# Generating per-sequence adapter weights: from a stage of its own to five pieces inside each feed-forward tile

## The chip, the cores and the metric

The kernel runs on one core of one Trainium2 chip. The metric is the device time of one execution in microseconds (us), over one launch. The engines of the core are TensorE (PE in the rows below, with its weight loads as PEld), VectorE (DVE), ScalarE (ACT), GpSimd (POOL) and SyncE (SP, which issues most of the transfers). Each engine runs its own list of instructions in order and waits on semaphores for the others.

## What is computed

Thirty-two sequences `x` of 128 tokens by 512 features pass through four conditioned layers. Each sequence has a condition vector of 128 numbers. The layers are cut here to what matters.

```python
# L0: layer norm, with a tanh of a linear map of the condition added
# L1: gated feed-forward with a quantized down projection
u = h @ up_w.T;  val, gate = split(u)          # up_w 4096 x 512
h = val * gelu(gate);  y = quant(h) @ ternary(down_w).T;  x = y + x
# L2: an adapter whose weights are generated from the condition
dWd = ((h_lang @ Wdd.T + bdd) * 0.1).reshape(B, 128, 512)   # Wdd: 65536 x 128
dWu = ((h_lang @ Wdu.T + bdu) * 0.1).reshape(B, 512, 128)   # Wdu: 65536 x 128
x = x + relu(x @ (Wd + dWd).T + bd) @ (Wu + dWu).T + bu
# L3: attention, then a gated feed-forward, both scaled by the condition
```

The generator is the pair `Wdd`, `Wdu`: 131,072 rows of 128 numbers, 64 MB in float32, of which every row is multiplied with the 32 condition vectors. Its result, `gen_dram`, is 32 x 128 x 1024 numbers (16 MB).

## The kernel before

The work is four stages, one after another, each written as one list of instructions per engine.

**`prepare`** (lines 187 to 431) streams the generator. `gen_t` is read in 64 chunks of 1 MB into a ring of eight buffers (`load`, L250). For each chunk TensorE runs 16 float32 matmuls (`generate`, L326) in which the piece of generator weights, 128 x 128, is the stationary operand and the condition streams past it, repeated up to four times (`cond_wide`), so that up to 128 columns move although only 32 are kept. VectorE scales the result by 0.1, adds the base weights and writes it to `staged` (`combine`, L407). Every eight chunks one 2 MB transfer writes 512-byte runs to `gen_dram` (L257). In the same stage the small conditions are computed (L303, L307) and the down weights are reduced to ternary values: the sum of magnitudes (L370), then three passes for each of four parts (L386 to L390).

**`phase_a`** (lines 438 to 774) does L0 and L1, one sequence (a tile) at a time. Its weights `up_t` (8 MB) are each split into a rounded part and a rest (`up_hi` on ScalarE, L558; `up_lo` on VectorE, L619), and each product is three matmuls of 128 x 512 (`product3`, lines 136 to 138). TensorE's order in a tile `t` is as follows. `up(t, j)` is one of four parts of the up projection, with 24 matmuls.

```python
up(t, 0); up(t, 1)
# 16 transposes of the quantized tile p = t - 1   (L753)
up(t, 2)
transpose_x(n)              # tile n = t + 1      (L740)
# 16 matmuls of the down projection of p          (L763)
up(t, 3)
```

VectorE multiplies gate and value (L626), takes the maximum (L629), and quantizes the whole tile at the start of the next (L674, L678, L681). GpSimd does the scalar parts of the norms and the two products of `x0` (L539, L541). ScalarE does the Gelu into a buffer `gelu` (L566) and copies. The middle tiles run in a hardware loop of four tiles.

The last two groups of the generator run at the head of `phase_a`, while its weights arrive.

**`phase_b`** (from line 784) is the adapter and the attention; it reads `gen_dram` one sequence at a time (L865) and uses the two adapter products (L1180, L1195). Its first tile is interleaved with the end of `phase_a`. **`phase_c`** is the last feed-forward. The order of all engines is written out by hand; no planner decides it.

Of the kernel before, what the change touches and what calls it, by code (L numbers as in the profile page):

```python
# [23 lines left out]
P = 128  # L24
# [13 lines left out]
GB = 16  # L38
CHUNKS = P // GB
GROUPS = 8  # L40
LAST_CHUNKS = (GROUPS - 2) * CHUNKS
RING = 8
LAST_ROUNDS = NT - 1
WIDE = 4
# [100 lines left out]
def build(nc, a, out):  # L145
# [14 lines left out]
    g.mean_w = keep("mean_w", [P, 4])  # L160
    g.half_neg = keep("half_neg", [P, 1])
    g.eps = keep("eps", [P, 2])
# [16 lines left out]
    with nc.Block() as block:  # L179
        last_chunks = prepare(nc, sem, g, a, keep.at, block)  # L180
        last_of_a = phase_a(nc, sem, g, a, Plan(nc, keep.at, "a"), block, last_chunks)
        last_of_b = phase_b(nc, sem, g, a, Plan(nc, after_keep, "b"), block, last_of_a)
        phase_c(nc, sem, g, a, Plan(nc, after_keep, "c"), out, block, last_of_b)
# [3 lines left out]
def prepare(nc, sem, g, a, start, block):  # L187


# [4 lines left out]
    half = J // 2 * C * 2 * 512 * 4  # L194
    sb = Plan(nc, start, "prepare")
    feature_w = sb("feature_w", [P, 5, D])
    row_w = sb("row_w", [P, 3, D])
    row3 = sb("row3", [NT, 3, D])
    row_out = sb("row_out", [NT, 3, D])
    base_b = sb("base_b", [P, 2 * D])  # L200
    assert sb.at <= start + half
    sb.at = start + half
    staged = [sb("staged0", [P, NT, P])]
    ring_67 = [sb(f"ring{i}", [P, GB, P]) for i in (6, 7)]
    assert sb.at == start + 2 * half
    down_raw = sb("down_raw", [P, Q, D])
    assert sb.at == start + 3 * half
    ring = [sb(f"ring{i}", [P, GB, P]) for i in range(6)] + ring_67
    staged.append(sb("staged1", [P, NT, P]))
    sb.at = g.end_at  # L210
    base = sb("base", [P, 2 * D])
    cond = sb("cond", [P, NT])
    cond_wide = sb("cond_wide", [P, WIDE, NT])
    ones = sb("ones", [P, P])
    w_sum = sb("w_sum", [P, 8])

    s_cond, s_rows, s_base = sem("s_cond"), sem("s_rows"), sem("s_base")
    s_down = g.parts
    s_ring = [sem(f"s_ring{i}") for i in range(RING)]
    s_const, s_ident = sem("s_const"), sem("s_ident")  # L220
    s_feature, s_feature_ready = sem("s_feature"), sem("s_feature_ready")
    s_row, s_row_tanh = sem("s_row"), sem("s_row_tanh")
    s_rowc, s_rows_stored = sem("s_rowc"), sem("s_rows_stored")
    s_base_ready, s_wsum, s_wtotal, s_wq = sem("s_base_ready"), sem("s_wsum"), sem("s_wtotal"), sem("s_wq")
    s_wide, s_weights = sem("s_wide"), sem("s_weights")
    s_gen, s_gen_out = sem("s_gen"), sem("s_gen_out")
    s_gen_stored = [sem("s_gen_stored0"), sem("s_gen_stored1")]
    last = Shared()
    last.feature_ready, last.rows_stored, last.base_ready = s_feature_ready, s_rows_stored, s_base_ready
    last.wq, last.ident, last.gen, last.gen_out, last.gen_stored = s_wq, s_ident, s_gen, s_gen_out, s_gen_stored  # L230

    def chunks(eng, body):

        pipeline(eng, body, 0, 2 * CHUNKS, GROUPS // 2 - 2, LAST_CHUNKS, 2 * CHUNKS, GROUPS * CHUNKS)

    def rest(body):

        def part(lo, hi):
            for t in range(lo, hi):
                body(Tile(0, t, 2 * CHUNKS, GROUPS * CHUNKS))  # L240
        return part

    @block.sync
    def _(sp):
        def load(t):
            if not t.static or t.off >= RING:
                wait(sp, s_gen, t - RING, 1, 1)
            group = t.m * 2 + t.off // CHUNKS
            k = t.off % CHUNKS
            sp.dma_start(ring[t.slot(RING)][:, :, :], a["gen_t"][group, :, k * GB:(k + 1) * GB, :])\  # L250
                .then_inc(s_ring[t.slot(RING)], 16)

        def store(t):
            wait(sp, s_gen_out, t, 1, 1)
            group = t.m * 2 + t.off // CHUNKS
            n = t.off // CHUNKS % 2
            sp.dma_start(g.gen_dram.rearrange("b p (g i) -> g p b i", i=P)[group, :, :, :],  # L257
                         staged[n][:, :, :]).then_inc(s_gen_stored[n], 16)

        def body(t):  # L260
            if t.static and t.off == 0:
                sp.dma_start(cond[:, :], a["cond_t"]).then_inc(s_cond, 16)
            load(t)
            if t.static and t.off == 0:
                sp.dma_start(base[:, :], a["base_w"]).then_inc(s_base, 16)
                sp.dma_start(base_b[:, :], a["base_b"]).then_inc(s_base, 16)
            if t.static and t.off == 2:
                sp.dma_start(feature_w[:, :, :], a["feature_w"]).then_inc(s_weights, 16)
                sp.dma_start(row_w[:, :, :], a["row_w"]).then_inc(s_weights, 16)
                for k in range(3):  # L270
                    sp.dma_start(row3[:, k, :], a["rows"][k:k + 1, :].to_broadcast([NT, D])).then_inc(s_rows, 16)
            if t.static and 4 <= t.off < 4 + C:
                k = t.off - 4
                part = slice(k * Q // C, (k + 1) * Q // C)
                sp.dma_start(down_raw[:, part, :], a["down_t"][:, part, :]).then_inc(s_down[k], 16)
            if t.off % CHUNKS == CHUNKS - 1 and t.off >= 2 * CHUNKS - 1:
                store(t - CHUNKS)

        chunks(sp, body)
        last.load = rest(body)  # L280
        last.store = rest(store)

    @block.gpsimd
    def _(pool):
        nc.gpsimd.memset(ones[:, :], 1.0).then_inc(s_const, 1)
        nc.gpsimd.memset(g.half_neg[:, :], -0.5).then_inc(s_const, 1)
        nc.gpsimd.memset(g.eps[:, 0:1], LN_EPS).then_inc(s_const, 1)
        nc.gpsimd.memset(g.eps[:, 1:2], RMS_EPS).then_inc(s_const, 1)
        nc.gpsimd.memset(g.ident[:, :], 0.0).then_inc(s_const, 1)
# [5 lines left out]

    @block.tensor
    def _(pe):
        def features():
            pe.wait_ge(s_weights, 32)
            for v in range(5):  # L300
                for c in range(C):
                    n = v * C + c
                    done = nc.tensor.matmul(bank[n // 16][:, n % 16 * NT:(n % 16 + 1) * NT],  # L303
                                            feature_w[:, v, c * P:(c + 1) * P], cond[:, :], start=True, stop=True)
            done.then_inc(s_feature, 1)
            for v in range(3):
                nc.tensor.matmul(bank[2 + v][0:NT, :], cond[:, :], row_w[:, v, :], start=True, stop=True)\  # L307
                    .then_inc(s_row, 1)

        def generate(t):  # L310
            if t.static and t.off == 3:
                features()
            if t.static and t.off == 9:
                pe.wait_ge(s_wsum, C)
                pe.wait_ge(s_const, 1)
                nc.tensor.matmul(bank[5][:, 0:C], ones[:, :], w_sum[:, 0:C], start=True, stop=True)\
                    .then_inc(s_wtotal, 1)
            wait_slot(pe, s_ring, t, 1)
            if not t.static or t.off >= 2:
                wait(pe, s_gen_out, t - 2, 1, 1)  # L320
            out = bank[6 + t.off % 2]
# [7 lines left out]
            done.then_inc(s_gen, 1)  # L329

        pe.wait_ge(s_cond, 16)
        pe.wait_ge(s_wide, 1)
        chunks(pe, generate)
        last.generate = rest(generate)

    @block.scalar
    def _(act):
        act.wait_ge(s_row_tanh, 1)
        nc.scalar.activation(row_out[:, 0, :], row_out[:, 0, :], ACT.Tanh).then_inc(s_row_tanh, 1)
        for v in (1, 2):  # L340
            act.wait_ge(s_row, v + 1)
            nc.scalar.activation(row_out[:, v, :], bank[2 + v][0:NT, :], ACT.Copy).then_inc(s_rowc, 1)
        act.wait_ge(s_rowc, 4)
        act.dma_start(g.row_dram.rearrange("v b d -> b v d"), row_out[:, :, :]).then_inc(s_rows_stored, 16)

    @block.vector
    def _(dve):
        raw = down_raw[:, :, :].rearrange("p q d -> p (q d)")
# [44 lines left out]
        def combine(t):  # L393
# [17 lines left out]
            if not t.static:  # L411
                return
# [1281 lines left out]
```

## Time and profile before

| what | value |
|---|---|
| device time, median of 3 runs | 2980.81 us (2980.51 to 2982.75) |
| profiled execution: span, first to last instruction | 2978.9 us |
| TensorE busy in that span | 2929.6 us (98%) |
| VectorE, ScalarE, GpSimd busy | 1205.0, 1023.1, 497.0 us |
| bytes moved by the core's transfers | 249.25 MB |
| first product of `phase_a` on TensorE | 257.78 us |
| last product of `phase_a` ends | about 1108.2 us |

The span is measured inside the profiled execution from its first to its last instruction; the runs' times also hold the little that lies around it (median less span: 1.9 us). Busy time of TensorE counts overlapping records once, so 98% says that it hardly ever stands still, and not that it does useful work at its full rate. All further times are in us from the start of the span, durations of single instructions in ns where they are called so.

### The profile page before, as it was taken

How to read it: one execution, taken by the hardware profiler on the slowest of the kernel's cores; microseconds unless marked ns; L12 is line 12 of the kernel's file. 1: busy time of each engine (PE TensorE's matmuls, PEld its weight loads, DVE VectorE, ACT ScalarE, POOL GpSimd, SP SyncE). 2: the span in 40 equal slices, each digit the busy share in tenths (PEclk: the TensorE clock that was granted, in tenths of full speed). 3: DMA queues.
4: the chain of work that ended last, by engine and by line, in shares of the span. 5: the costliest groups of instructions: out<-in, count | busy, mean ns of one | idle time of the engine just before them, and what ended most of it. 6: DMA issues, size and time to landing. Idle time of an engine off the chain costs nothing.

```text
span 2978.9 us, 41513 instructions
## 1 busy us (share of the span) xinstructions
PE 2929.6 (98%) x15472; PEld 2424.7 (81%) x15472; DVE 1205.0 (40%) x1973; ACT 1023.1 (34%) x1915; POOL 497.0 (17%) x540
## 2 busy tenths in 40 slices
PE   9999999999999998999999999999999999999998
PEld 8998777777777776888888888788888888888887
DVE  4224444444444445555555555432222222222222
ACT  0012222222222226555565555542332323232321
POOL 0001211221112201111111111121221212121212
PEclk9999999999999998999999999999999999999999
DMA  9996111010000112121111111322212112112121
GB/s 391 382 385 220 33 33 31 22 32 32 32 30 23 32 51 84 54 70 54 53 53 53 61 62 61 110 75 68 68 48 76 61 58 68 54 64 75 61 75 56
DMA packets 116932, 249.25 MB, mean 84 GB/s; under 512 B 9744, under 2 KB 42512, under 8 KB 106960
## 3 DMA queue, kind: packets, MB, share of 16 engines
q1 hardware_dynamic: 116704, 247.45, 23.9%
q8 instruction: 79, 1.29, 0.2%
q14 instruction: 37, 0.30, 0.0%
q10 hardware_dynamic: 112, 0.20, 0.0%
HBM read 205.47 MB, written 42.14 MB: 83 GB/s over the span
## 4 chain that ended last, share of the span: by engine, by line
PE 82%; DVE 7%; ACT 4%; issue 3%; DMA 2%; POOL 1%; SPq 1%; ACTq 0%; DVEq 0%; POOLq 0%
PE bank L136 22%; PE bank L138 22%; PE bank L137 22%; PE bank L326 6%; PE bank L763 4%; DVE b_k_lo L1091 3%; PE bank L1122 3%; ACT b_k_hi L996 2%; DMA prepare_ring<-in_gen_t 2%; PE bank L1160 1%; PE bank L753 1%; PE bank L1180 1%; PE bank L1195 1%; DVE b_shifted L1044 1%; DVE b_top L1041 1%
## 5 line engine op out<-in xcount | busy, mean ns | idle before, releaser
L136 PE MATMUL bank<-a_up_hi,a_h_hi 128*128 128x512 f32 x1024 | 407.7, 398 | 1.3 <-DVE prepare_staged L407 0.8
L136 PE MATMUL bank<-c_u_hi,c_w_hi 128*128 128x512 f32 x1024 | 403.7, 394 | 0.0
L138 PE MATMUL bank<-c_u_hi,c_w_lo 128*128 128x512 f32 x1024 | 401.5, 392 | 0.0
L137 PE MATMUL bank<-c_u_lo,c_w_hi 128*128 128x512 f32 x1024 | 401.3, 392 | 0.0
L138 PE MATMUL bank<-a_up_hi,a_h_lo 128*128 128x512 f32 x1024 | 399.4, 390 | 0.0
L137 PE MATMUL bank<-a_up_lo,a_h_hi 128*128 128x512 f32 x1024 | 399.1, 390 | 0.0
L1520 DVE TENSOR_TENSOR c_prod<-bank,c_prod 128x512 f32<-128x512 f32 x128 | 88.6, 692 | 642.7 <-PE bank L138 642.7
L1405 POOL TENSOR_TENSOR c_d_lo<-c_d_raw,c_d_hi 128x512 fp32r<-128x512 f32 x128 | 164.9, 1288 | 778.0 <-ACT c_d_hi L1446 778.0
L626 DVE TENSOR_TENSOR a_hidden<-bank,a_gelu 128x512 f32<-128x512 f32 x128 | 88.3, 690 | 399.8 <-PE bank L138 399.8
L326 PE MATMUL bank<-prepare_cond_wide,prepare_ring 128*128 128x128 f32 (+3 forms) x2048 | 234.0, 278 | 13.7 <-DMA prepare_ring<-in_gen_t 13.6
L326 PEld LDWEIGHTS bank<-prepare_cond_wide,prepare_ring 128*128 128x128 f32 x2048 | 233.4, 195 | 15.2 <-issue 14.2
L136 PEld LDWEIGHTS bank<-a_up_hi,a_h_hi 128*128 128x128 f32 x1024 | 192.4, 188 | 43.6 <-DVE a_up_lo L619 0.9
L138 PEld LDWEIGHTS bank<-c_u_hi,c_w_lo 128*128 128x128 f32 x1024 | 192.2, 188 | 43.0
L137 PEld LDWEIGHTS bank<-c_u_lo,c_w_hi 128*128 128x128 f32 x1024 | 192.4, 188 | 41.9
L136 PEld LDWEIGHTS bank<-c_u_hi,c_w_hi 128*128 128x128 f32 x1024 | 192.3, 188 | 41.9 <-issue 0.4
L138 PEld LDWEIGHTS bank<-a_up_hi,a_h_lo 128*128 128x128 f32 x1024 | 192.2, 188 | 40.7
L1443 ACT ACTIVATE c_prod<-bank 128x512 f32<-128x512 f32 x128 | 76.6, 598 | 431.8 <-PE bank L138 430.7
L137 PEld LDWEIGHTS bank<-a_up_lo,a_h_hi 128*128 128x128 f32 x1024 | 192.4, 188 | 39.1
L566 ACT ACTIVATE a_gelu<-bank 128x512 f32<-128x512 f32 x128 | 76.1, 595 | 376.2 <-PE bank L138 376.2
L138 PE MATMUL bank<-c_d_hi,c_s_lo 128*128 128x512 f32 x512 | 199.6, 390 | 0.0
L137 PE MATMUL bank<-c_d_lo,c_s_hi 128*128 128x512 f32 x512 | 199.6, 390 | 0.0
L136 PE MATMUL bank<-c_d_hi,c_s_hi 128*128 128x512 f32 x512 | 199.6, 390 | 0.0
(191 smaller groups left out, 4764.6 us busy)
## 6 DMA issues: line engine op xcount, KB each, us to landing
prepare_ring<-in_gen_t SPq DMA_DIRECT2D x64, 1024.0 KB, 15.2
c_d_raw<-in_out_t SPq DMA_DIRECT2D x128, 256.0 KB, 2.8
gen_dram<-prepare_staged SPq DMA_DIRECT2D x8, 2048.0 KB, 19.8
a_x<-in_x SPq DMA_DIRECT2D x32, 256.0 KB, 2.7
a_shift<-row_dram SPq DMA_DIRECT2D x32, 256.0 KB, 3.4
a_raw_up_raw<-in_up_t SPq DMA_DIRECT2D x4, 2048.0 KB, 12.1
x_dram<-a_x SPq DMA_DIRECT2D x32, 256.0 KB, 2.0
b_first_adapter<-gen_dram SPq DMA_DIRECT2D x16, 512.0 KB, 3.7
```

The costliest lines, as they stand in the source:

```text
L136: nc.tensor.matmul(out, a[0], b[0], start=first, stop=False)
L137: nc.tensor.matmul(out, a[0], b[1], start=False, stop=False)
L138: return nc.tensor.matmul(out, a[1], b[0], start=False, stop=last)
L326: done = nc.tensor.matmul(out[:, k * NT:(k + copies) * NT], ring[t.slot(RING)][:, k, :], cond_wide[:, 0:copies, :].rearrange("p w b -> p ( ...
L566: nc.scalar.activation(gelu[j % 2][:, :], gate_bank[j % 2][:, :], ACT.Gelu).then_inc(s["gelu"], 1)
L626: nc.vector.tensor_tensor(part, val_bank[j % 2][:, :], gelu[j % 2][:, :], ALU.mult)\
L763: done = nc.tensor.matmul(y_bank[:, :], hq_t[:, f, :], g.down_q[:, f, :], start=(f == 0), stop=(f == Q - 1))
L1091: last = nc.vector.tensor_tensor(k_lo[t.slot(2)][rows, :, r, :], b_qkt[rows, :].rearrange("p (c k) -> p c k", c=C), k_hi[t.slot(2)][rows, ...
L1122: last = nc.tensor.transpose(dst[:, c * P:(c + 1) * P], src[:, c * P:(c + 1) * P], g.ident[:, :])
L1405: nc.gpsimd.tensor_tensor(d_lo[j % 2][:, :], d_raw[j % 2][:, :], d_hi[j % 2][:, :].bitcast(F32), ALU.subtract).then_inc(s["d_lo"], 1)
L1443: nc.scalar.activation(prod[:, :], b_gate[:, :], ACT.Silu).then_inc(s["silu"], 1)
L1520: nc.vector.tensor_tensor(prod[:, :], b_hid[:, :], prod[:, :], ALU.mult).then_inc(s["prod"], 1)
```

## The change

`prepare` is gone. What it did moves into `phase_a`, in another form:

- **The operands swap.** The condition, 128 x 32, is now the stationary operand, and generator weights stream past it. A *gen* is 1/128 of the generator: 0.5 MB, eight slabs of 128 columns. TensorE does it in four matmuls of 256 columns (L689); matmul `j` writes its 32 rows of output to partitions 32j to 32j+31 of one bank, so the four lie in the four column groups of the array.
- **Five gens per tile** stand between the parts of the tile's own work, from tile 2 to tile 27.
- **ScalarE** moves each gen out of the bank, times 0.1, into one of two `stage` buffers (L403). After four gens SyncE issues four transfers (`flush`) of 128-byte runs into `gen_dram`. The ring has two buffers of 0.5 MB.
- **The base weights** are added later: in `phase_b` GpSimd adds `base` (128 x 1024) to each loaded adapter (L874), with a new semaphore `adp` before its use.
- **The start** is ordered anew: conditions, rows and weight splitting come first; down weights are read in two buffers, summed in tile 0 and made ternary in tile 1, two of the four parts being read a second time.
- **Inside a tile** the transposes of the quantized tile are split in two halves around `up(t, 2)` with one bank, `down(p)` goes behind `up(t, 3)`, Gelu writes straight into `hidden`, `x_hat` and `x1` are written in place, and the residual of a tile is added one tile later. All 32 tiles are written out, without the hardware loop.

```diff
-GB = 16
-GROUPS = 8
-RING = 8
-WIDE = 4
+GK = 8
+GI = P // 4
+FLUSH = 4
+GENS = 8 * P // GK
+GENS_PER_TILE = 5
+FIRST_GEN_TILE = 2
-        def generate(t):
...
-            for k in range(GB):
-                copies = min(WIDE, GB - k)
-                done = nc.tensor.matmul(out[:, k * NT:(k + copies) * NT], ring[t.slot(RING)][:, k, :],
-                                        cond_wide[:, 0:copies, :].rearrange("p w b -> p (w b)"),
-                                        start=True, stop=True)
+        def generate(t, k):
+            for i in gens_of(t)[k:k + 1]:
+                pe.wait_ge(s_ring[i % 2], 16 * (i // 2 + 1))
+                if i:
+                    pe.wait_ge(s_gen_out, i)
+                for j in range(4):
+                    done = nc.tensor.matmul(
+                        gen_bank[j * NT:(j + 1) * NT, 0:GK * GI].rearrange("b (k i) -> b k i", k=GK),
+                        cond[:, :], ring[i % 2][:, :, j * GI:(j + 1) * GI], start=True, stop=True)
+                done.then_inc(s_gen, 1)
+        def load_gen(i):
+            if i >= 2:
+                sp.wait_ge(s_gen, i - 1)
+            sp.dma_start(ring[i % 2][:, :, :], a["gen_t"][i // 16, :, i % 16 * GK:(i % 16 + 1) * GK, :])\
+                .then_inc(s_ring[i % 2], 16)
+        def flush(n):
+            sp.wait_ge(s_gen_out, FLUSH * (n + 1))
...
+            for j in range(4):
+                sp.dma_start(g.gen_dram[:, j * GI:(j + 1) * GI, at:at + FLUSH * GK],
+                             stage[n % 2][j * NT:(j + 1) * NT, :, :]).then_inc(s_gen_stored[n % 2], 16)
+        def gen_out(t, k):
+            for i in gens_of(t)[k:k + 1]:
+                n, q = divmod(i, FLUSH)
+                act.wait_ge(s_gen, i + 1)
...
+                if n >= 2 and q == 0:
+                    act.wait_ge(s_gen_stored[n % 2], 16 * 4 * (n // 2))
+                nc.scalar.activation(stage[n % 2][:, :, q * GK:(q + 1) * GK].rearrange("q i k -> q k i"),
+                                     gen_bank[:, 0:GK * GI].rearrange("q (k i) -> q k i", k=GK),
+                                     ACT.Copy, scale=DELTA).then_inc(s_gen_out, 1)
         def body(t):
             n, p = t + 1, t - 1
             up(t, 0)
+            generate(t, 0)
...
             up(t, 1)
+            transpose_h(p, 0)
+            generate(t, 1)
             up(t, 2)
-            if n.exists:
-                transpose_x(n)
+            transpose_h(p, 1)
+            if n.exists:
+                transpose_x(n)
+            generate(t, 2)
             up(t, 3)
+            generate(t, 3)
+            down(p)
+            generate(t, 4)
+        def add_base(n):
+            if n.exists:
+                wait_slot(pool, s_x1, n, 2)
+                nc.gpsimd.tensor_tensor(adapter[n.slot(2)][:, :], adapter[n.slot(2)][:, :], base[:, :], ALU.add)\
+                    .then_inc(s["adp"], 1)
```

The order of TensorE around the end of a tile of `phase_a` was this before (`a_h_q` is the quantized tile, `a_hq_t` its transpose, `a_x_n` the next tile's normed input; the names in brackets are the semaphores waited for):

```order
L138 MATMUL bank<-a_up_hi,a_h_lo_1250 128x512
L740 MATMUL bank<-keep_ident,a_x_n 128x128 [waits a_s_h_lo,a_s_xn]
L740 MATMUL bank<-keep_ident,a_x_n 128x128 x3
L763 MATMUL bank<-keep_down_q,a_hq_t 128x512 [waits a_s_x1,a_s_hqt]
L763 MATMUL bank<-keep_down_q,a_hq_t 128x512 x15
L136 MATMUL bank<-a_up_hi,a_h_hi_1249 128x512 [waits a_s_gelu]
L137 MATMUL bank<-a_up_lo,a_h_hi_1249 128x512
```

Now the same engine has, from the end of `up(t, 3)` to the first product of the next tile:

```order
L138 MATMUL bank<-a_up_hi,a_h_lo_68 128x512
L689 MATMUL bank<-a_ring_89,a_cond 32x256 [waits a_gen_out,a_ring1]
L689 MATMUL bank<-a_ring_89,a_cond 32x256 x3
L701 MATMUL bank<-keep_down_q,a_hq_t 128x512 [waits a_s_x1,a_s_hqt]
L701 MATMUL bank<-keep_down_q,a_hq_t 128x512 x15
L689 MATMUL bank<-a_ring_88,a_cond 32x256 [waits a_gen_out,a_ring0]
L689 MATMUL bank<-a_ring_88,a_cond 32x256 x3
L136 MATMUL bank<-a_up_hi,a_h_hi_67 128x512 [waits a_s_gelu,a_s_h_lo]
```

Two gens of four narrow matmuls each stand around the down projection, which came behind `up(t, 2)` before; each gen waits for its ring buffer and for ScalarE to have emptied the bank.

SyncE's list in such a tile is now as follows (`a_ring` holds a gen's weights, `a_stage` four gens' results); before it had only the loads of `x` and the shift and the store of `x1`.

```order
L263 DMA a_x_71<-in_x 128x512 [waits a_s_x0]
L292 DMA a_shift_73<-row_dram 128x512
L285 DMA x_dram<-a_x_1_63 128x512 [waits a_s_x1]
L271 DMA a_ring_89<-in_gen_t 128x1024 [waits a_gen]
L271 DMA a_ring_88<-in_gen_t 128x1024 [waits a_gen]
L271 DMA a_ring_89<-in_gen_t 128x1024 [waits a_gen]
L279 DMA gen_dram<-a_stage_91 32x32x32 [waits a_gen_out]
L279 DMA gen_dram<-a_stage_91 32x32x32 x3
L271 DMA a_ring_88<-in_gen_t 128x1024 [waits a_gen]
```

The flush and the loads share one queue in program order, so a load that is issued behind a flush moves behind its packets.

ScalarE's list at the very start, which the start of tile 0 hangs on, is now as follows (`row_out` is the table of rows that goes out to `row_dram` and comes back as `shift`):

```order
L453 DMA row_dram<-a_early_row_out 32x3x512 [waits a_rowc]
L377 ACTIVATE a_up_hi<-a_raw_up_raw 128x4096 [waits landed0]
L457 DMA a_shift_72<-row_dram 128x512 [waits a_rows_stored]
L457 DMA a_shift_73<-row_dram 128x512
L417 ACTIVATE a_x_n,a_stats_76<-a_x_0_62 128x512 [waits a_s_x0]
L377 ACTIVATE a_up_hi<-a_raw_up_raw 128x4096 [waits landed1]
L427 ACTIVATE a_x_n<-a_x_0_62,a_stats_76 128x512 [waits a_s_rstd1]
L439 ACTIVATE a_h_hi_66<-bank,keep_cond_f 128x128 [waits a_feature_ready,a_s_xn_t]
```

The second part of the weights is split between two steps of the first tile's norm; before, all this lay beside the generator.

## Rows read from the trace of the kernel before

**Rows 1.** The page: the span, and busy time of each engine with its share

```profile
span 2978.9 us, 41513 instructions
PE 2929.6 (98%) x15472; PEld 2424.7 (81%) x15472; DVE 1205.0 (40%) x1973; ACT 1023.1 (34%) x1915; POOL 497.0 (17%) x540
```

**Rows 2.** Windows: stretch, length, busy PE, PEld, DVE, ACT, POOL, clock, DMA share, GB/s

```profile
100.00:162.00 62.00, 62.00 (x558) 62.00 (x557) 11.76 (x17) 0.00 (x0) 0.00 (x0) 1.00 1.03 389
...
300.00:400.00 100.00, 100.00 (x498) 78.20 (x496) 47.40 (x94) 23.50 (x47) 20.02 (x24) 1.00 0.10 32
```

**Rows 3.** Timeline, first product of phase_a: start, length, instruction, idle before and releaser

```profile
257.78 0.50 PE L136 MATMUL bank<-a_up_hi,a_h_hi 128*128 128x512 f32 x1 [0.78 <-DVE prepare_staged L407]
```

**Rows 4.** Chain that ended last, phase_a and start of phase_b: start, length, work

```profile
298.93 3.45 PE bank L763 x16
...
319.65 0.28 PE bank L136
...
320.17 0.23 PE bank L138
...
325.63 3.45 PE bank L763 x16
...
1099.29 3.47 PE bank L763 x16
...
1108.00 0.24 PE bank L138
...
1134.27 0.86 PE bank L1195 x2
```

**Rows 5.** Page, groups by line: form, count, busy us, mean ns, idle before

```profile
L136 PE MATMUL bank<-a_up_hi,a_h_hi 128*128 128x512 f32 x1024 | 407.7, 398 | 1.3 <-DVE prepare_staged L407 0.8
...
L326 PE MATMUL bank<-prepare_cond_wide,prepare_ring 128*128 128x128 f32 (+3 forms) x2048 | 234.0, 278 | 13.7 <-DMA prepare_ring<-in_gen_t 13.6
...
L136 PEld LDWEIGHTS bank<-a_up_hi,a_h_hi 128*128 128x128 f32 x1024 | 192.4, 188 | 43.6 <-DVE a_up_lo L619 0.9
```

**Rows 6.** Timeline of the conditions in prepare: small features, then narrow rows

```profile
19.10 4.65 PE L303 MATMUL bank<-prepare_cond,prepare_feature_w 128*128 128x32 f32 x40
23.69 4.46 PE L307 MATMUL bank<-prepare_row_w,prepare_cond 128*32 128x512 f32 x6
...
24.97 0.18 PEld L307 LDWEIGHTS bank<-prepare_row_w,prepare_cond 128*32 128x32 f32 x1 [0.68 <-issue]
25.82 0.18 PEld L307 LDWEIGHTS bank<-prepare_row_w,prepare_cond 128*32 128x32 f32 x1 [0.68 <-issue]
```

**Rows 7.** Window inside the narrow rows, same columns as rows 2

```profile
24.30:24.60 0.30, 0.30 (x2) 0.00 (x0) 0.00 (x0) 0.00 (x0) 0.00 (x0) 0.50 1.06 437
```

**Rows 8.** Groups by line, VectorE and ScalarE, of operations that the new start lines up

```profile
L619 DVE TENSOR_TENSOR a_up_lo<-a_raw_up_raw,a_up_hi 128x4096 fp32r<-128x4096 f32 x4 | 17.7, 4418 | 0.0
L370 DVE TENSOR_REDUCE prepare_w_sum<-prepare_down_raw 128x1 f32<-128x2048 f32 x4 | 9.1, 2270 | 0.0
L386 DVE TENSOR_SCALAR prepare_down_raw<-prepare_down_raw,keep_mean_w 128x2048 f32<-128x2048 f32 x4 | 5.1, 1278 | 0.0
...
L558 ACT ACTIVATE a_up_hi<-a_raw_up_raw 128x4096 fp32r<-128x4096 f32 x4 | 14.5, 3619 | 155.2 <-DMA a_raw_up_raw<-in_up_t 155.2
```

**Rows 9.** Transfers by line: count, KB each, median us from issue to landing

```profile
a_shift<-row_dram SPq DMA_DIRECT2D x32, 256.0 KB, 3.4
row_dram<-prepare_row_out ACTq DMA_DIRECT2D x1, 192.0 KB, 7.4
```

**Rows 10.** Transfers from 257 to 275 us, GB/s in 40 slices of 0.45 us

```profile
GB/s 36 36 0 24 317 281 271 278 280 294 295 295 292 294 295 295 292 295 291 217 230 386 223 123 164 123 196 346 373 241 18 0 0 0 0 0 0 0 0 0
```

**Rows 11.** Transfers from 1.0 to 2.2 us: packets, MB, share of 16 engines

```profile
q1 hardware_dynamic: 144, 0.02, 9.0%
```

**Rows 12.** Timeline of VectorE around a tile's end: last product's reader, end of quantizing

```profile
414.67 0.69 DVE L626 TENSOR_TENSOR a_hidden<-bank,a_gelu 128x512 f32<-128x512 f32 x1 [4.62 <-PE bank L138]
...
420.16 0.69 DVE L681 TENSOR_SCALAR a_h_q<-a_h_q 128x2048 bf16<-128x2048 bf16 x1
```

More of the change, by code:

```diff
@@ L184, in build @@
     nc.clear_and_free_semaphores(held)
-def prepare(nc, sem, g, a, start, block):
-    bank = g.bank
[L194 to L211, printed above, removed]
-    cond = sb("cond", [P, NT])
[L213 to L241, printed above, removed]
@@ L243, in _ @@
     @block.sync
     def _(sp):
[L245 to L251, printed above, removed]
-        def store(t):
[L254 to L258, printed above, removed]
@@ L260, in body @@
-        def body(t):
[L261 to L277, printed above, removed]
@@ new lines, in body @@
+        def body(t):
+            n = t + 2
+            if n.exists:
+                wait(sp, s["x0"], t, 1, 1)
+                load_x(n)
+                sp.dma_start(shift[n.slot(2)][:, :], g.row_dram[0, n.i, :].unsqueeze(0).to_broadcast([P, D]))\
+                    .then_inc(s_shift[n.slot(2)], 16)
+            store(t - 2)
+            if t.i == 0:
+                for k in (2, 3):
+                    sp.wait_ge(s_wsum, k - 1)
+                    load_down(k, g.parts[k])
+            if t.i == 1:
+                for k in (0, 1):
+                    sp.wait_ge(s_wq, 4 + 3 * (k + 1))
+                    load_down(k, s_again[k])
+                sp.wait_ge(s_wq, 4 + 3 * 3)
+                load_gen(0)
+                load_gen(1)
+            for i in gens_of(t):
+                if i + 2 < GENS:
+                    load_gen(i + 2)
+                if i % FLUSH == FLUSH - 1:
+                    flush(i // FLUSH)
@@ L283, in _, with final @@
+        load_x(Tile(0, 1))
+        for j in range(2, J):
+            sp.dma_start(up_raw[:, j, :, :, :], a["up_t"][j, :, :, :, :]).then_inc(g.landed[j], 16)
+        for k in range(2):
+            load_down(k, g.parts[k])
+        run(body)
+        def final():
+            body(Tile(0, NT))
+            store(Tile(0, NT - 1))
+        end.sync = final
     @block.gpsimd
     def _(pool):
-        nc.gpsimd.memset(ones[:, :], 1.0).then_inc(s_const, 1)
-        nc.gpsimd.memset(g.half_neg[:, :], -0.5).then_inc(s_const, 1)
+        nc.gpsimd.memset(g.half_neg, -0.5).then_inc(s_const, 1)
@@ L706, in _, with final, features @@
         nc.vector.bn_aggr(stats[0][:, 6:8], stats[0][:, 0:6]).then_inc(s["meanvar"], 1)
-        last.combine(chunk, chunk + 1)
+        rows_last()
         layer_norm(first_tile)
-        last.combine(chunk + 1, chunk + 5)
         weights_lo(0)
-        last.combine(chunk + 5, chunk + 8)
         weights_lo(1)
-        last.combine(chunk + 8, chunk + 10)
         h_lower(first_tile)
-        last.combine(chunk + 10, chunk + 2 * CHUNKS)
-        run(dve, body)
-        end.vector = body
+        run(body)
+        def final(fill):
+            body(Tile(0, NT), fill)
+            residual(Tile(0, NT - 1))
+        end.vector = final
     @block.tensor
     def _(pe):
+        def features():
+            pe.wait_ge(s_cond, 16)
+            pe.wait_ge(s_row_w, 16)
+            for v in range(3):
+                nc.tensor.matmul(bank[2 + v][0:NT, :], cond[:, :], row_w[:, v, :], start=True, stop=True)\
+                    .then_inc(s_row, 1)
+            pe.wait_ge(s_weights, 16)
+            for v in range(5):
+                for c in range(C):
+                    n = v * C + c
+                    done = nc.tensor.matmul(bank[n // 16][:, n % 16 * NT:(n % 16 + 1) * NT],
+                                            feature_w[:, v, c * P:(c + 1) * P], cond[:, :], start=True, stop=True)
+            done.then_inc(s_feature, 1)
         def up(t, j):
```

526 lines of the change are left out of this document (249 added, 277 removed).

## The prediction

> **What bounds the kernel now.** I read the page first: TensorE is busy in 98% of the span, the other compute engines in 17 to 40% [rows 1], so time is saved only by taking work or waits off TensorE, or by moving it into its waits. Since that share is an average, I then read two windows. From 100 to 162 us the generator runs: clock 1.00 of full speed (the 2.4 GHz level), transfers at a share of 1.03 and 389 GB/s, and 558 records in 62 us, 0.111 us each [rows 2]. A matmul leaves two records, one for each pass of a float32 operand (1024 matmuls, 2048 records [rows 5]), and 2048 x 0.111 is 228 us: TensorE and the transfers are both at their limit there. The first product of `phase_a` starts at 257.78 [rows 3]. From 300 to 400 us TensorE is busy in all 100 us, and the transfers are at a share of 0.10 [rows 2]. In the chain that ended last the reader sees the same 16 matmuls every 26.68 us, (1099.29 - 298.93)/30, with nothing between the tiles but TensorE's own work [rows 4]. So `phase_a` has room on every other engine and in the transfers, and none on TensorE. The last product ends at 1108.2 [rows 4].
>
> **What goes away.** The stage ahead of 257.78 us, but only so far as the new start is shorter than it, and as the gens cost less on TensorE than they save.
>
> **The new start**, to the first product of tile 2. I line up its chain by rows. The first transfers come 5 us after the start (estimate: the 0.8 MB of `row_w` are 2 us at 389 GB/s [rows 2], and packets land from about 1 us on [rows 11]). Narrow rows 4.5 us and small features 4.7 [rows 6], and the few additions and copies on VectorE and ScalarE, about 4 (estimate), make 19. The rows go out to memory in 7.4 and come back as `shift` in 3.4 [rows 9]: about 32 with the steps between. The norm's first half takes 2; part 1 of `up_hi`, which stands between the two halves on ScalarE, 3.6 (L558), and the last subtraction of weights on VectorE 4.4 (L619) [rows 8], with the transposes beside them: first product at 44.5. Then VectorE, not TensorE, sets tile 0: two sums of magnitudes at 2.27, two parts of `up_lo` at 4.4, part 3 of `up_hi` at 3.6 between them [rows 8], four products of gate and value at 0.69 [rows 12], and the next tile's norm, about 5: 25 us, and with short waits tile 1 starts at 72.5. In tile 1 VectorE quantizes tile 0 (to 83) and makes twelve ternary passes at 1.278 [rows 8], 15 us, with its four products and a norm: 104, and `down(0)` 3.45 [rows 4] ends at 107. Bounds: with nothing ahead of the row chain and tiles 0 and 1 at TensorE's pace from 40, 93; with another round trip (10.8 [rows 9]) and one more part of the weights late, 122.
>
> **Thirty tiles** from there at 26.68 are 800.4. In the last, `down(30)` moves behind the last product, but it stands ahead of the short work of the seam there, so what it gives ahead it takes behind; 0.4 is added for the transposes through one bank (estimate). Put where the last product stood before, that is 107 + 800.4 + 0.4 = 907.8, and 1108.2 - 907.8 = 200.4 us are to be shared with the gens.
>
> **The gens.** There are 128, and so the whole sign hangs on what one costs TensorE. No row shows four narrow matmuls in four column groups. A pass of 256 float32 columns is half of 512, and L1195 has two passes of 512 in 0.86 [rows 4]: 0.213. Four matmuls of two passes are eight passes. From the nearest row, the narrow rows L307, I learn that two weight loads in the same 32 columns came 0.85 us apart [rows 6] at the lower clock level, 0.50 of full speed (1.2 GHz) [rows 7]. That is a pass of 512 at half the rate (0.43 x 2), with the load hidden under the pass ahead: passes of one column group run one behind the other, without a gap. Of neighbouring groups nothing is shown. Around a gen come two changes of form, by the 0.28 against 0.23 after such a change [rows 4] at least 0.05, by twice the 0.17 of a product that a record (398 ns, L136 [rows 5]) overlaps its successor (spacing 0.227, three products in a row [rows 4]) at most 0.35; I take 0.2.
>
> - Serial, eight passes: 8 x 0.213 + 0.2 = 1.91 a gen, 244 in all.
> - All groups at once, two passes deep: 0.63, 80 in all.
> - Staggered: the second pass of a group waits for its first, and beside it the first of the next group starts, in program order. Five slots: 1.07 + 0.2 = 1.27, 162.6 in all.
>
> I take the staggered case, as it asks only that different columns be independent and that starts keep to the order written. Saved: 200.4 - 162.6 = 37.8, which gives a span of 2941.1.
>
> The Trainium skill, "TensorE: Matmul & The Clock Gate", section on packing small matmuls, says that column tiles run concurrently while matmuls start and end in program order, and gives 2.38 times for three. The four groups in the change are such tiles, and 8 passes in 5 slots would be 1.6 times, so the rule taken as it stands speaks for something between the second and third case: at 2.38 times a gen would be 0.72 + 0.2, 118 in all, and the span 2896 (an estimate by that page). The trace of before has no two column groups side by side, so it neither bears this out nor denies it.
>
> **What is hidden, and by what.** ScalarE's five copies a tile, about 0.45 each (estimate, between 0.23, which is 256 columns of L558's 3.619 us for 4096 [rows 8], and the 0.69 of 512 columns on VectorE [rows 12]), lie in the 76% it is idle (23.5 of 100 [rows 2]). GpSimd's addition of `base`, about 2.6 a tile of `phase_b` (estimate), lies in its idle time (17% busy [rows 1]); if its cover were gone in every tile it would be 83. The bank is emptied while the next part of `up` runs, 5.4 us (24 products at 0.227 [rows 4]); around `down` there are only 3.45, still more than 0.45. Quantizing is done 6.2 us after the last product (414.67 less its wait to 420.85 [rows 12]), and the first transposes now come behind two parts, 10.9: covered. Loads of 0.5 MB take 1.3 us at 389 GB/s [rows 2], and a tile's five are 6.7 of 32 us. Gelu and the residual only change their buffer or tile.
>
> **The flush** is the transfer whose cost I can't read off. It writes 64 MB / 4 = 16 MB in runs of 128 bytes, 131,072 packets, 256 for each of 16 engines in a flush. From below: 144 packets of mostly 128 bytes took 9.0% of 16 x 1.2 us [rows 11], 1.73 engine-us, 12 ns each. From above: the 2 MB store of 512-byte runs ran at 293 GB/s [rows 10], 18.3 an engine, 28 ns each. So a flush takes 3 to 7 us, and a load behind it comes that much later; a buffer is refilled over two gaps of 5 to 9 us, so that this is hidden. From some 49 ns a packet (256 x 49 is 12.5 us, less than two gaps in all) loads would come late; at 80 the transfers' share of a tile (320 packets of each engine by 80 ns, with 8 us of loads) is its whole 33 us.
>
> The Trainium skill, "DMA: Bandwidth & Descriptors", Specifications, speaks against the flush: writes below 512 bytes fall short of line rate, as memory is read, changed and written. The 128-byte rows of before are reads, so no run here shows such a write; if it doubled the 28 ns, 56 would lie just past the 49 at which loads begin to come late.
>
> **The rivals.** (1) *Serial*: the groups don't run side by side. For it: L307's passes came in line [rows 6]; against it: those lay in one group. 200.4 - 244.5 is 44 lost: 3025 by the runs' median (2996 to 3054). This is the case on the other side; it decides from 1.57 us a gen (200.4/128). (2) *Concurrent*: 200.4 - 80.6 is 120 saved: 2861 (2832 to 2892). For it: nothing in the rows forbids it; against it: each matmul has two passes in one group. (3) *Flush-bound*: at 100 ns a packet a tile takes 320 x 0.1 + 8 = 40 us in place of 33, 26 times; 180 us lost against the forecast, near 3120. For it: 128-byte runs; against it: the 12 to 28 ns.
>
> **How the numbers follow.** The profiled execution's span is 1.9 us below the median of the runs (2980.8), so 2941 becomes 2943; with a start of 93 to 122 and a form change of 0.05 to 0.35 (19 us either way) the likeliest case has 2912 to 2973 as its own range. Chances: staggered 0.47, serial 0.23, concurrent 0.18, flush-bound 0.12. The range leaves out flush-bound and the lower edge of concurrent: 2850 to 3040. A measurement of this kernel can tell 0.2%, 6 us, from no change. Concurrent, nine tenths of staggered and an edge of the stalls: 0.62 faster; 0.07 within; serial and flush-bound make the rest, 0.31.
>
> **What would show it.** The four matmuls of a gen on TensorE: from the first pass to the product behind it 1.27 us (1.9 serial, 0.6 concurrent); tile 2 near 107; the period of a tile 26.7 + 5 x 1.27 = 33.0; no wait of TensorE on ring buffers; a flush landing within 7 us; the clock at 1.00. It is wrong if a gen costs over 1.57, if loads wait on the flush, or if the start passes 122.

## The result and the profile after

The changed kernel takes 2884.56 us in the median of four runs (2883.24 to 2887.03), the kernel before beside it 2981.78 (2980.51 to 2983.43): a ratio of 0.9677, with a 95% interval of 0.9663 to 0.9691. That is 97 us saved. The time lies inside the stated range, but the likeliest case was to save 38 and the kernel saved two and a half times that: the forecast took the wrong one of its cases for the gens. The profiled execution has a span of 2883.0 us, 95.9 less than the one of [rows 1], and all sums below are made on these two.

The first lines of the page answer to [rows 1]: span, and busy time of each engine.

```profile
span 2883.0 us, 38814 instructions
...
PE 2801.1 (97%) x14448; PEld 2205.7 (77%) x14448; DVE 1162.0 (40%) x1907; ACT 1097.6 (38%) x2043; POOL 579.1 (20%) x574
```

TensorE is still what bounds the kernel. The windows of a stretch with gens and of one behind the last gen (columns as in [rows 2]) show it busy throughout, at the full clock, while the transfers' share in the first is 0.51 where it was 0.10.

```profile
130.00:880.00 750.00, 750.00 (x4243) 522.51 (x4241) 302.69 (x595) 236.87 (x444) 121.95 (x146) 1.00 0.51 133
890.00:1000.00 110.00, 110.00 (x555) 83.75 (x554) 47.94 (x94) 26.98 (x51) 16.93 (x19) 1.00 0.15 41
```

In the chain that ended last the 16 matmuls of the down projection give the period of a tile, as L763 did in [rows 4] (start, length, work).

```profile
111.59 6.50 PE bank L701 x16
...
296.56 3.56 PE bank L701 x16
327.03 3.56 PE bank L701 x16
...
932.08 3.47 PE bank L701 x16
...
985.59 3.47 PE bank L701 x16
```

A tile with five gens takes 30.47 us (327.03 - 296.56), a late one without gens 26.75 ((985.59 - 932.08)/2). So a gen costs (30.47 - 26.75)/5 = 0.743 us of TensorE, where 1.27 was forecast. TensorE's timeline shows such a gen (start, length, instruction), as seen up to 326.46, then up to 326.66, and the next work.

```profile
326.39 0.42 PE L689 MATMUL bank<-a_ring,a_cond 128*32 128x256 f32 x4
...
326.39 0.64 PE L689 MATMUL bank<-a_ring,a_cond 128*32 128x256 f32 x8
326.96 3.63 PE L701 MATMUL bank<-keep_down_q,a_hq_t 128*128 128x512 bf16 x16
```

The reader is to see that four passes, one for each column group, have started almost together by 326.46, that the other four join them by 326.66, and that the next work stands 0.57 us behind the start. All eight passes take the time of two.

The start is on the other side of the account. The rows show the row store, its way back (L457), the first product, and the first product of tile 2 (start, length; the store and the loads are on ScalarE's queue).

```profile
23.88 0.40 ACTq L453 DMA_DIRECT2D row_dram<-a_early_row_out  x1
...
32.89 0.86 ACTq L457 DMA_DIRECT2D a_shift<-row_dram  x2
...
50.63 0.80 PE L136 MATMUL bank<-a_up_hi,a_h_hi 128*128 128x512 f32 x1 [3.70 <-DVE a_h_lo L542]
...
117.74 0.58 PE L136 MATMUL bank<-a_up_hi,a_h_hi 128*128 128x512 f32 x1
```

Tile 2 starts at 117.7, where 107 was forecast. Behind the seam the kernels agree: the first four transposes of `b_x_n` stand at 1026.2 after and at 1121.6 before, 95.4 apart, and the spans differ by 95.9.

### The profile page after: what moved, and what is told of

Its sections match the earlier page's. It is cut to its first block, busy times and chain, and to the rows that moved or that the text cites. A ratio compares the mean times of both kernels' runs of the same rounds, so it can differ in the third digit from the quotient of the medians.

```text
span 2883.0 us, 38814 instructions
## 1 busy us (share of the span) xinstructions
PE 2801.1 (97%) x14448; PEld 2205.7 (77%) x14448; DVE 1162.0 (40%) x1907; ACT 1097.6 (38%) x2043; POOL 579.1 (20%) x574
## 4 chain that ended last, share of the span: by engine, by line
PE 81%; DVE 7%; ACT 5%; issue 3%; DMA 2%; POOL 1%; SPq 0%; DVEq 0%; ACTq 0%; POOLq 0%
PE bank L136 23%; PE bank L138 22%; PE bank L137 22%; PE bank L701 4%; DVE b_k_lo L1068 3%; PE bank L1099 3%; PE bank L689 3%; ACT b_k_hi L973 2%; PE bank L1158 1%; PE bank L1137 1%; PE bank L679 1%; PE bank L1173 1%; DVE b_shifted L1021 1%; DVE b_top L1018 1%; ACT b_x_n L960 1%
## 5 line engine op out<-in xcount | busy, mean ns | idle before, releaser
L136 PE MATMUL bank<-a_up_hi,a_h_hi 128*128 128x512 f32 x1024 | 415.2, 405 | 7.7 <-DVE a_h_lo L542 3.7
L524 DVE TENSOR_TENSOR a_hidden<-bank,a_hidden 128x512 f32<-128x512 f32 x128 | 88.4, 691 | 489.9 <-PE bank L138 489.9
L385 ACT ACTIVATE a_hidden<-bank 128x512 f32<-128x512 f32 x128 | 76.5, 597 | 279.1 <-PE bank L138 267.9
L1430 ACT ACTIVATE c_s_hi<-c_prod 128x512 fp32r<-128x512 f32 x128 | 80.6, 630 | 242.0 <-DVE c_prod L1499 242.0
L403 ACT ACTIVATE a_stage<-bank 128x256 f32<-128x256 f32 x128 | 83.2, 650 | 226.5 <-PE bank L689 226.5
```

The costliest lines, as they stand in the source:

```text
L136: nc.tensor.matmul(out, a[0], b[0], start=first, stop=False)
L403: nc.scalar.activation(stage[n % 2][:, :, q * GK:(q + 1) * GK].rearrange("q i k -> q k i"), gen_bank[:, 0:GK * GI].rearrange("q (k i) -> q ...
L524: nc.vector.tensor_tensor(part, val_bank[j % 2][:, :], part, ALU.mult).then_inc(s["hid"], 1)
L1430: nc.scalar.activation(s_hi[j % 2][:, :], prod[:, :], ACT.Copy).then_inc(s["s_hi"], 1)
```

## The experiments

All times are medians. In each set of runs the kernel before was run beside them, between 2979.9 and 2982.1; the changed kernel's 2884.6 is the point from which gains and losses are counted. Since the kernel before moved by 2 us between sets, a difference of 2 us is not read. Three theories stood against each other for the gens. **Q**: each column group works through its own passes, and groups don't wait for each other. **R**: a narrow pass is simply short, and groups don't matter. **S**, which the prediction had chosen: passes start in program order, so that a group's second pass holds up the next group.

**All four matmuls in one column group.**

```diff
-                        gen_bank[j * NT:(j + 1) * NT, 0:GK * GI]...
+                        gen_bank[(j if i == 0 else (0, 0, 0, 0)[j]) * NT:..., 0:GK * GI]...
```

> From gen 1 on all four matmuls of a gen write the same 32 partitions, so all lie in one column group (three quarters of the generated weights are left out; the work on TensorE is as large as before). Theory Q, each column group works through its own passes and doesn't wait for the others: now eight passes lie in one group, 8 x 0.213 + 0.31 = 2.01 us a gen where the changed kernel has 0.743, so +161 us, about 3045. Rival R, a narrow pass is simply short and groups don't matter: no change, 2885. Rival S, passes start in program order, and passes of one group follow each other: as Q.

It took 3048.5 us (ratio 1.0221, 1.0204 to 1.0238), slower than the kernel before. A gen on TensorE now reads:

```profile
335.48 1.91 PE L689 MATMUL bank<-a_ring,a_cond 128*32 128x256 f32 x8
337.33 0.50 PE L136 MATMUL bank<-a_up_hi,a_h_hi 128*128 128x512 f32 x1
```

Eight passes take 1.85 us to the next product (337.33 - 335.48) where they took 0.57 in four groups. So a pass does take its 0.21, (1.85 - 0.57)/6, and R falls: without the column groups the change would have been the loss that the prediction's serial rival describes (3025).

**Two column groups, in the order 0, 0, 1, 1, and in the order 0, 1, 0, 1.** The same line, with `(0, 0, 1, 1)[j]` and `(0, 1, 0, 1)[j]`.

> The four matmuls of a gen go to two column groups, in the order 0, 0, 1, 1 (half of the generated weights are left out). Q: each group has four passes, side by side: 4 x 0.213 + 0.31 = 1.16 us a gen, +53 us, about 2938. S: group 1 can't start before the last pass of group 0 has started, so seven slots: 7 x 0.213 + 0.31 = 1.80, +134, about 3019. R: 2885.

> As the kernel with the order 0, 0, 1, 1, but in the order 0, 1, 0, 1 (half of the generated weights are left out). Q: the order doesn't matter, 2938 again. S, with the two passes of a matmul one behind the other in program order: five slots, 5 x 0.213 + 0.31 = 1.38, +80, about 2965. If the first passes of neighbouring matmuls are brought together ahead of the second ones: four slots, 2938 here but more in the order 0, 0, 1, 1. R: 2885.

They took 2939.0 (0.9856, 0.9839 to 0.9872) and 2939.3 (0.9859, 0.9842 to 0.9875): the same, and Q's 2938. S is out by 80 us for the one order and by 26 for the other. TensorE's timeline of the first order shows it directly; these rows are one gen, seen up to 333.24, 333.65 and 333.87.

```profile
333.21 0.42 PE L689 MATMUL bank<-a_ring,a_cond 128*32 128x256 f32 x2
...
333.21 0.63 PE L689 MATMUL bank<-a_ring,a_cond 128*32 128x256 f32 x4
...
333.21 0.85 PE L689 MATMUL bank<-a_ring,a_cond 128*32 128x256 f32 x6
```

The passes come two by two, 0.22 us apart. Two have begun by 333.24, and no group can have two going at once (the kernel with one group shows them in line), so one of them belongs to group 1, whose first matmul is the third in the program; it began before the second one, which is in group 0. Within a column group the passes come in line; across groups the starts don't keep to the program's order.

**One matmul a gen.** `for j in range(4 if i == 0 else 1)`.

> From gen 1 on only the first of the four matmuls of a gen is left (three quarters of the generated weights are left out), copies and transfers as before. Q: the other three lay beside it, so a gen still takes two passes, 0.74 us: 2885, within 10. R, eight short passes one behind the other: two of eight are left, about 0.42 a gen, -41 us, 2844.

2882.2 us (0.9664, 0.9648 to 0.968), 2 us from the changed kernel, and R's 2844 is out again. Three of the four matmuls lie beside the first and cost next to nothing: a tile takes 30.37 us in this trace where it took 30.47, which is 0.02 us a gen for all three.

**The price of a piece.** From gen 1 on a single matmul of 32 columns stands for the four of 256.

```diff
+                if i:
+                    done = nc.tensor.matmul(gen_bank[0:NT, 0:NT], cond[:, :], ring[i % 2][:, 0, 0:NT], ...)
-                for j in range(4):
+                for j in range(0 if i else 4):
```

> From gen 1 on a gen is one matmul of 32 columns in place of four of 256 (nearly all generated weights are left out); copies and transfers as before. What stays is the price of a piece: 0.31 plus two passes of 32 columns, 0.05, 0.36 us a gen in place of 0.743, so -49 us, about 2836. Rival, the price is not fixed but grows with the passes: down to 0.1 a gen, -82 us, about 2803.

2836.1 us (0.9513, 0.9498 to 0.9528): the 49 us of a fixed price. The 0.31 of the expectation was only what two passes leave of 0.743; the period of a tile in this kernel's chain gives it without that (the down projection again; one of its 16 records is missing).

```profile
283.49 3.40 PE bank L704 x15
...
312.02 3.40 PE bank L704 x15
```

A tile takes 28.53 us, so a piece costs (28.53 - 26.75)/5 = 0.36, of which two passes of 32 columns are 0.05; 0.30 to 0.31 stay. The other kernels agree: by their tiles (30.47, 32.64 in the order 0, 0, 1, 1, and 36.87 in one group) a gen of two, four and eight passes in its deepest group costs 0.743, 1.18 and 2.02 us, which is 0.213 a pass and some 0.31 besides. The prediction's bounds for the price were 0.05 and 0.35.

**Two gens in one piece.** If the price is of the piece, fewer pieces are better. Four of a tile's five gens now stand in two pairs; the second of a pair goes to a bank that is free there. The copies on ScalarE and the places of the pieces in TensorE's list move with them (not shown).

```diff
+    PARTS = (slice(0, 2), slice(2, 3), slice(3, 5))
+    def place(i):
+        return ((gen_bank, 1), (tr_bank, 2), (gen_bank, 1), (gen_bank, 0), (q_bank, 2))[i % GENS_PER_TILE]
...
-            for i in gens_of(t)[k:k + 1]:
+            for i in gens_of(t)[PARTS[k]]:
```

> Four of a tile's five gens stand in two pairs, one gen right behind the other in another bank (the second one of a pair in a bank that is free at that point); all is computed. Theory Q with a fixed price of about 0.31 us for each piece put between the tile's own products, whatever its length: a pair has four passes in each column group, 4 x 0.213 + 0.31 = 1.16 us in place of 2 x 0.743, so 0.31 saved 51 times, 16 us: about 2869. Rival, the 0.31 belongs to each gen (its eight passes drag on): no change, 2885.

2880.8 us (0.966, 0.9647 to 0.9673): 4 us saved and not 16, which fits neither side. The chain of this kernel shows the reason for a part of it.

```profile
183.85 1.00 PE bank L700 x16
...
213.75 1.00 PE bank L700 x16
...
243.65 1.00 PE bank L700 x16
...
263.52 0.61 PE bank L700 x8
274.41 0.64 PE bank L700 x8
...
303.91 1.00 PE bank L700 x16
```

A pair takes 1.00 us where a single gen takes 0.57, so the second adds 0.43, its two passes and no more, though it has waits on semaphores of its own: that speaks for the borders between narrow and full matmuls as the place of the 0.31, and against the waits. What it is made of there was not tried. A tile takes 29.90 (213.75 - 183.85), 0.57 less than before, near the theory's two times 0.31. But the two tiles from 243.65 to 303.91 take 60.26 and not 59.80, and the pair between them is torn apart. TensorE's timeline names the cause: before the second half of that pair, and longer in another tile, it waits for the ring.

```profile
263.45 1.07 PE L700 MATMUL bank<-a_ring,a_cond 128*32 128x256 f32 x16
...
273.48 0.64 PE L700 MATMUL bank<-a_ring,a_cond 128*32 128x256 f32 x8
274.41 0.64 PE L700 MATMUL bank<-a_ring,a_cond 128*32 128x256 f32 x8 [0.29 <-DMA a_ring<-in_gen_t]
...
395.58 0.64 PE L700 MATMUL bank<-a_ring,a_cond 128*32 128x256 f32 x8 [1.40 <-DMA a_ring<-in_gen_t]
```

SyncE's list shows what stands ahead of that load: a flush, of which the issue alone holds the queue for 3.8 us, and the load that the second gen needs comes behind it, though its buffer was free from 264.5 on, when the pair before had ended (263.45 + 1.07).

```profile
264.79 3.82 SPq L284 DMA_DIRECT2D gen_dram<-a_stage  x4
268.65 0.67 SPq L276 DMA_DIRECT2D a_ring<-in_gen_t  x1
```

There are six such waits of TensorE in the trace, 5.8 us in all; that is half of the 12 us that are missing, and the rest of them stays open.

**The flush four times and twice.** The prediction had put a threshold of 49 ns a packet on the flush. In the changed kernel a packet of 128 bytes took 13 ns in the median. Here each flush is written several times, each time to a table of its own.

```diff
-            for j in range(4):
-                sp.dma_start(g.gen_dram[:, ...
+            for j in range(4 * REPEAT):
+                to = (g.gen_dram, *g.more)[j // 4]
+                j %= 4
+                sp.dma_start(to[:, ...
```

> Every flush is written four times, to four copies of the table in memory. A packet of 128 bytes took 13 ns in the median in the trace of the changed kernel, so four times is as 52 ns: by the prediction's threshold of 49 ns loads just begin to come late, 0 to 20 us lost, 2885 to 2905. Rival, the single flush is already at the edge (writes of 128 bytes are slow in a way that the packets' records don't show): a tile grows to well over 33 us, over 2960.

3093.4 us (1.0377, 1.0361 to 1.0393): 209 us lost, ten times what I had allowed. The rows are of SyncE, and of TensorE behind this flush and the one before it.

```profile
330.08 15.06 SPq L283 DMA_DIRECT2D gen_dram<-a_stage  x16
345.19 1.75 SPq L273 DMA_DIRECT2D a_ring<-in_gen_t  x2
```

```profile
318.89 0.20 PEld L693 LDWEIGHTS bank<-a_ring,a_cond 128*32 128x32 f32 x8 [6.28 <-DMA a_ring<-in_gen_t]
...
351.15 0.20 PEld L693 LDWEIGHTS bank<-a_ring,a_cond 128*32 128x32 f32 x8 [7.10 <-DMA a_ring<-in_gen_t]
```

SyncE is held for 15 us by the issue of 16 transfers, about as long as their packets take (1024 on each engine by 13 ns are 13.3), and a load behind them is not even issued until then. The gen at 351.15, which needs that load, starts 21.1 us behind the start of the flush. In the changed kernel's trace the gen in that place starts 14.3 to 18.7 us behind the start of its flush, so issue (15.1 in the median) and the load's own way (5.8) are 2 to 7 us too long. That is what TensorE's 31 waits show, 2.3 to 7.1 us on its weight loads. They are not the whole loss. The windows from the first gen to the last, of this kernel and of the changed one, and one behind the wait at 351.15, show the other part (columns as in [rows 2]).

```profile
121.50:1105.50 984.00, 831.74 (x4369) 576.43 (x4394) 311.07 (x606) 246.95 (x460) 125.71 (x152) 0.91 0.75 154
```

```profile
123.40:899.80 776.40, 776.40 (x4394) 542.25 (x4394) 310.51 (x606) 245.79 (x460) 126.02 (x152) 1.00 0.50 132
```

```profile
351.20:356.00 4.80, 4.80 (x17) 3.21 (x18) 0.00 (x0) 1.14 (x3) 0.74 (x2) 0.50 0.86 297
```

The gens' stretch is 207.6 us longer. TensorE stands still for 152.3 of them, and for the other 55.3 it is busy with the same work at a granted clock of 0.91 in the mean: out of the wait before 351.15, for one, it comes at 0.50. My threshold had left out the load's own way. The expectation below counts the load against two gaps of some 12.5 us, and shares the loss out as 6.5 us a flush; by the rows above the room is 14.3 us or more. By either sum twice the flush costs nothing.

> Every flush is written twice. With four copies SyncE took 15.4 us to issue a flush, a load behind it landed 3.4 to 4.5 us later, and TensorE waited about 6.5 us once per flush (32 x 6.5 = 208). Theory, one sum for it: issue of the flush + landing of the load less the two gaps of about 12.5 us. With two copies 7.7 + 4 is below 12.5: no loss, 2885, within 8. Rival, any longer flush delays TensorE in proportion: a third of the 208, 70 us, 2955.

2884.8 us (0.9682, 0.9667 to 0.9696): nothing lost. SyncE issues such a flush in some 7.2 us, a load lands in 3.9, and the 11.1 of both stay under the 14.3; TensorE has no wait for the ring in this trace. The single flush of the change (3.4 and 3.4) is well covered.

**The rows ahead of the features.** On VectorE the copies of the small features go behind the last steps of the rows.

```diff
         rows_first()
-        conditions()
         token_stats(first_tile)
...
         rows_last()
+        conditions()
         layer_norm(first_tile)
```

> On VectorE the last three steps of the rows and the statistics of tile 0 stand ahead of the copies of the small features, which wait for 40 cold matmuls; all is computed. Theory: the rows' way out to memory and back as the shift sets the first product (50.6 us after the start), and VectorE holds it up behind the features: the store goes out some 9 us earlier, first product near 42, and 6 to 9 us saved: 2876 to 2879. Rival: the arrival of the 8 MB of weights or the features set the start anyway: within 2 us of 2885.

2877.2 us (0.9651, 0.9638 to 0.9664), 7.4 saved. The row store goes out at 12.68, not 23.88, and the first product comes at 42.65:

```profile
12.68 0.40 ACTq L453 DMA_DIRECT2D row_dram<-a_early_row_out  x1
...
42.65 0.80 PE L136 MATMUL bank<-a_up_hi,a_h_hi 128*128 128x512 f32 x1 [3.70 <-DVE a_h_lo L542]
```

So the rows' way out and back set the start, and it was held up by a wait on VectorE for something that it didn't need. Of the 11.2 us by which the store is earlier, 8.0 reach the first product.

**A better kernel.** The pairs, with each flush issued at the end of a tile, behind both loads of the next pair; and the same with the rows early.

```diff
-                if i % FLUSH == FLUSH - 1:
-                    flush(i // FLUSH)
+                if i % GENS_PER_TILE == GENS_PER_TILE - 1 or i == GENS - 1:
+                    first = max(0, i + 1 - GENS_PER_TILE if i < GENS - 1 else i // GENS_PER_TILE * GENS_PER_TILE)
+                    for n in range(first // FLUSH, (i + 1) // FLUSH):
+                        flush(n)
```

> As the kernel with two pairs a tile, but SyncE issues the flushes behind both loads of the next pair, at the end of a tile; all is computed. Theory: a tile of the pairs that no load holds up took 29.9 us where the changed kernel has 30.47, and the rest of the 16 us was lost where a flush stood between the two loads of a pair, so that the second came late. With the flush behind both, 26 x 0.57, 15 us, are saved against the changed kernel: about 2870. Rival, the pair itself drags in some tiles: 2881 as before.

> The pairs with later flushes and the rows ahead of the features together; all is computed. The two gains lie in different stretches, so they add: 15 + 7.4 us below the changed kernel's 2884.6, about 2862. Rival, the start's gain is taken back by a load that then comes late, or the flushes' gain was none: 2873 to 2877.

2870.2 us (0.9633, 0.9619 to 0.9646) and 2864.0 us (0.961, 0.9597 to 0.9623). Moving the flush out from between the two loads gives 8 us by the ratios (0.966 to 0.9633) and 10.5 by the medians, more than the 5.8 of the waits, though by no more than the runs' intervals allow. The pairs' gain comes out as the theory has it, 14.3 for 15, and TensorE has no wait for the ring in this trace. The last kernel is the fastest here, 21 us faster than the changed kernel; the two gains of 14.3 and 7.4 add up but for 1 us.

## Why the prediction was wrong

- **What bounds the kernel** held: TensorE before and after, at the full clock, with room in the transfers.
- **The frame of the sum** held. 200.4 us were to be shared with 128 gens; with the measured price and start, 200.4 - 10.7 - 128 x 0.743 is 94.6, and the spans differ by 95.9.
- **The step that failed is the choice of the staggered case**, five slots and 1.27 us a gen where the trace has 0.743, "as it asks only that different columns be independent and that starts keep to the order written". The first half is true. The second isn't: the runs with two groups in two orders show the same time, and group 1's first matmul starts ahead of group 0's second one, which stands before it in the program. Eight passes are two deep, so that the form that the prediction called concurrent, "all groups at once, two passes deep", is the true one. It was given 0.18 because the rows had passes of one group alone, which say nothing of two; the reason against it, that each matmul has two passes in one group, is true and makes the depth two, not five.
- The Trainium skill, "TensorE: Matmul & The Clock Gate", section on packing small matmuls, says that matmuls of different tiles start and end strictly in program order. The run in the order 0, 0, 1, 1 differs: 2939.0 us where that order would give 3019, and two passes that begin within 0.03 us of each other, where group 0's second matmul stands between them in the program. The measurement decides. The Trainium skill's figure of 2.38 times for three tiles would have put the span at 2896 by the prediction's estimate, nearer than the 2941 of the sum; here four groups gave 1.85/0.57 = 3.2 times.
- **The price of the piece** was mis-sized the other way: 0.2 was taken, 0.31 measured, within the bounds of 0.05 to 0.35. With it the concurrent case is 0.43 + 0.31 = 0.74 a gen, as in the trace. The predicted 2861 for that case was low by 14 us of this and 10.7 of the start.
- **The start** was mis-sized: 117.7 for 107, within 93 to 122. The rows went out at 23.88, where the sum has 19. Ahead of them the first matmul stood at 6.81 and not at 5, the features waited 1.14 us for their weights, and their 40 matmuls took 6.97 us, not 4.65, with the granted clock at 0.64 in the mean. The way out took 9.0 us for 7.4 and the way back as the shift 6.7 for 3.4 (the weights were still arriving beside it, which may be why; it wasn't tried). So the first product was 6.1 us late (50.63 for 44.5). And `down(0)`, behind a wait of TensorE of 4.6 us, ran at 1.2 GHz and took 6.5 for 3.5. These are the windows of the features and of `down(0)`, columns as in [rows 2], the clock before the transfers' share:

```profile
13.10:20.00 6.90, 6.90 (x40) 6.82 (x40) 0.00 (x0) 0.00 (x0) 0.00 (x0) 0.64 1.02 435
112.00:117.00 5.00, 5.00 (x13) 1.74 (x12) 4.72 (x12) 0.00 (x0) 1.69 (x2) 0.50 0.00 0
```

- **The hidden work** was hidden: GpSimd's addition of `base` took 2.41 us in each tile of `phase_b` (2.6 forecast), and `phase_b` with `phase_c` takes as long as before, to 0.6 us; ScalarE's copy took 0.65 (0.45 forecast).
- **The flush** was hidden, with 13 ns a packet at the lower of the two bounds. The threshold of 49 ns was wrong, because the load's own way was left out of it, and the two gaps of 12.5 are by the rows 14.3 us or more from the flush's start: by the corrected sum it is near 33 (an estimate, (14.3 - 5.8)/256), still above both bounds.
- The Trainium skill, "DMA: Bandwidth & Descriptors", Specifications, says that writes under 512 bytes fall short of line rate. The row agrees in kind: 128 bytes in 13 ns are 9.8 GB/s an engine, against the 18.3 of 512-byte runs [rows 10]. But the packets are shorter in time, and that is what counts for a load that waits behind them.

## What to carry to other kernels

When an operand has few rows (32 here), put it in the array as the stationary one and give its matmuls different column groups; count the passes of the deepest group and not those of all, and add a fixed price for each time that the array's form changes, so few long pieces beat many short ones. Before forecasting a loss or a gain that hangs on one unseen rule, give the cases of that rule chances by what the rows really exclude: a row of one group says nothing of two. On a queue that issues in order, a bulky transfer costs what stands behind it, issue and landing together, so put it behind the loads that somebody waits for.

## What the runs showed that was not expected

Passes of float32 in different column groups start 7 to 13 ns apart, whatever stands between them in the program, and then run side by side at full pace; even three of four matmuls are then almost free (2882.2 against 2884.6 us). The issue of a transfer of 1024 runs of 128 bytes holds SyncE for about 0.9 us, much as long as its packets take to drain (15.06 us for 16). And TensorE came out of a wait of 4.6 us at the lower clock level (0.50 granted), so that 16 matmuls took 6.5 us in place of 3.5; behind the ring's waits the lower clock is part of what the fourfold flush costs, 55 of its 208 us.
